# Duplicate counts of a graph attention: keys compared in PSUM and masked in one instruction, in place of a product of two SBUF matrices

**Profiler page.** The page is one execution under the profiler, slowest core; times in us unless marked ns, Lnnn a source line. Parts: engine busy times, 40 slices in busy tenths (PEclk is TensorE's granted clock), DMA queues, the critical chain, the costliest instruction groups (busy, mean ns, idle before and its releaser), DMA issues.

```text
span 3616.1 us, 67384 instructions
## 1 busy us (share of the span) xinstructions
PE 2423.3 (67%) x14044; PEld 1906.0 (53%) x14044; DVE 2491.5 (69%) x10828; ACT 1719.3 (48%) x4561; POOL 2618.6 (72%) x2966
## 2 busy tenths in 40 slices
PE   5888886888466666620019987756668875667888
PEld 3444445667355555510018865545557664556777
DVE  6777777999455555538866668873338887556898
ACT  2333325777344444411114457761116665556787
POOL 5777763767788888854457778867778883777885
PEclk9999998999777777765556579985669998555999
DMA  7355546888233333349962249982229997223998
GB/s 264 124 203 199 207 153 189 275 272 262 54 42 41 41 40 41 41 102 315 314 195 53 52 125 319 313 272 52 52 75 349 334 337 241 52 52 94 314 319 283
DMA packets 328238, 638.54 MB, mean 177 GB/s; under 512 B 61073, under 2 KB 89777, under 8 KB 321993
## 3 DMA queue, kind: packets, MB, share of 16 engines
q1 hardware_dynamic: 233406, 501.99, 41.5%
q0 software_dynamic: 90944, 133.85, 16.8%
q10 hardware_dynamic: 3786, 1.65, 0.2%
HBM read 371.35 MB, written 277.50 MB: 179 GB/s over the span
## 4 chain that ended last, share of the span: by engine, by line
POOL 21%; issue 13%; DVE 6%; DMA 6%; ACT 5%; PE 3%; SPq 1%; POOLq 0%; DVEq 0%; ACTq 0%
POOL sums L773 11%; POOL got L734 7%; POOL tidx L762 3%; DMA got<-rowsg,gidx 3%; ACT n_h L1039 3%; DVE out_stats L1703 2%; DMA got<-rows,gidx 1%; PE bank L1175 1%; PE bank L1291 1%; DVE out_mv L1710 1%; ACT out_sd L1078 1%; ACT e_h L913 1%; DVE n_t L1803 1%; ACT n_ht L1053 0%; DVE e_stats L1485 0%
## 5 line engine op out<-in xcount | busy, mean ns | idle before, releaser
L734 POOL DMA_INDIRECT got<-rows,gidx x588 | 603.2, 1026 | 239.6 <-issue 169.6
L773 POOL DMA_INDIRECT sums<-parked,tidx x588 | 593.5, 1009 | 107.1 <-POOL tidx L762 92.1
L1039 ACT ACTIVATE n_h<-ring 128x128 f32<-128x128 f32 x1176 | 482.3, 482 | 49.9 <-DVE ring L1759 44.3
L1318 PE MATMUL bank<-ring,ident 128*128 128x128 f32 x2352 | 459.1, 277 | 0.0
L1185 PE MATMUL bank<-parked 128*128 128x512 f32 x784 | 375.0, 622 | 78.4 <-DVE parked L1577 75.1
L1175 PE MATMUL bank<-ident,e_h 128*128 128x128 f32 x588 | 138.5, 380 | 393.7 <-ACT e_h L913 392.7
L787 POOL DMA_INDIRECT attsums<-ring,sidx x196 | 312.8, 1596 | 79.4 <-issue 62.3
L1318 PEld LDWEIGHTS bank<-ring,ident 128*128 128x128 f32 x2352 | 361.2, 194 | 0.0
L1469 DVE COPY gidx<-src_i 128x4 int32 (+1 forms) x225 | 43.3, 192 | 456.2 <-DMA got<-rows,gidx 213.2
L1175 PEld LDWEIGHTS bank<-ident,e_h 128*128 128x128 f32 x588 | 94.6, 191 | 440.8 <-ACT e_h L913 369.8
L1291 PE MATMUL bank<-ident,n_h 128*128 128x128 f32 x1176 | 199.1, 293 | 189.6 <-ACT n_h L1039 168.4
(11 more groups left out here) (191 smaller groups left out, 6708.4 us busy)
## 6 DMA issues: line engine op xcount, KB each, us to landing
ring<-sums SPq DMA_DIRECT2D x392, 264.0 KB
ring<-rows SPq DMA_DIRECT2D x392, 264.0 KB, 4.9
rows<-ring SPq DMA_DIRECT2D x294, 264.0 KB
ring<-attsums SPq DMA_DIRECT2D x98, 264.0 KB
rowsg<-ring SPq DMA_DIRECT2D x98, 264.0 KB
ring<-rowsg SPq DMA_DIRECT2D x98, 264.0 KB
sums<-parked SPq DMA_DIRECT2D x16, 1584.0 KB
attsums<-parked SPq DMA_DIRECT2D x16, 1584.0 KB
```

Of the source, the lines that this page charges most:

```text
L734: pool.indirect_dma_start(out=got[:, b, j, 0:width], out_offset=None, in_=table[:, :], in_offset=bass.IndirectOffsetOnAxis(ap=gidx[:, b, j ...
L773: pool.indirect_dma_start(out=sums[:, :], out_offset=bass.IndirectOffsetOnAxis(ap=tidx[:, t % 16:t % 16 + 1], axis=0), in_=parked[:, t, :] ...
L1039: last = nc.scalar.activation(n_h[:, b, k, :], x_data(phase, g)[:, k, :], ACT.Relu, bias=x_col(phase, g, k, COL_C), scale=x_col(phase, g, ...
L1318: last = nc.tensor.matmul(o, lhsT=ident[:, :], rhs=s_rows(phase, g)[:, k, 0:D], start=False, stop=(bias is None or k == K - 1))
```

**Old kernel.**

| what | value |
| --- | --- |
| time, median of 3 runs (lowest to highest) | 3622.25 us (3621.85 to 3624.84) |
| the profiled execution: its time, its span | 3617.81 us, 3616.1 us |
| busy share of the span: GpSimd (POOL) | 72% |
| VectorE (DVE) | 69% |
| TensorE matmul (PE) | 67% |
| ScalarE (ACT) | 48% |

**Task.**

```python
def _L1_gnn_ref(embeds, qW, kW, vW, rows, cols, n_nodes):   # rows = src, cols = dst
    q = (embeds[rows] @ qW).reshape(-1, H, Dh)
    k = (embeds[cols] @ kW).reshape(-1, H, Dh)
    v = (embeds[cols] @ vW).reshape(-1, H, Dh)
    expAtt = jnp.exp(jnp.clip(jnp.einsum('ehd,ehd->eh', q, k), -10.0, 10.0))
    attNorm = jax.ops.segment_sum(expAtt, rows, num_segments=n_nodes)
    att = expAtt / (attNorm[rows] + 1e-08)
    res = (att[..., None] * v).reshape(-1, D)
    return jax.ops.segment_sum(res, rows, num_segments=n_nodes)
```

**Patch.** The four reductions in `sum_rows`, which multiplied `eq` by `earlier`, are replaced by four instructions that read the spread keys from bank 7 again, compare them with the edge's key, multiply by `earlier` and sum into `dup`. TensorE's next spread into bank 7 now waits for them too, through a new semaphore, `a_dup`, which also replaces one count of VectorE's own chain.

```diff
+        a_dup = Signal(sem("a_dup"), 1, 2)
...
                 def spread_keys(r):
                     pe.wait_ge(slots_ready.sem, slots_ready.after(r, ATT * ROUNDS))
                     pe.wait_ge(a_eq.sem, a_eq.before(r, 1))
+                    pe.wait_ge(a_dup.sem, a_dup.before(r, 1))
                     for j in range(TPR):
                         last = spread((0, 1), r, j, bank[7][:, j * P:(j + 1) * P])
                     last.then_inc(a_spread.sem, 1)
...
-                own.open(7)
+                own.open(6)
...
                     for j in range(TPR):
-                        last = nc.vector.tensor_tensor_reduce(
-                            out=dup_out[:, j, :], in0=eq[:, b, j, :, :].rearrange("p a e -> p (a e)"),
-                            in1=earlier[:, j % 2, :], scale=1.0, scalar=0.0, op0=ALU.mult, op1=ALU.add,
-                            accum_out=dup[:, j:j + 1])
-                    own.mark(last)
+                        q = j // 2
+                        last = nc.vector.scalar_tensor_tensor(
+                            out=dup_out[:, j, :], in0=bank[7][:, 256 * q:256 * q + 256],
+                            scalar=src_f[:, bass.ds(r.scaled(TPR, j), 1)], in1=earlier[:, j % 2, :],
+                            op0=ALU.is_equal, op1=ALU.mult, accum_out=dup[:, j:j + 1])
+                    last.then_inc(a_dup.sem, 1)
+                    dve.wait_ge(a_dup.sem, a_dup.after(r))
                     own.wait()
```

More of the change, by code:

```diff
@@ L384, in gnn_stack_kernel @@
         credited = [counts_ready, dst_parked, rounds_landed, h_ready, turned, ht_ready, htm_ready, y_ready, scanned, msg_ready, seg_done, seg_out,
-                    a_h, a_turned, a_ht, a_qkv, a_q, a_logit, a_exp, a_res, a_sum, a_out, a_eq]
+                    a_h, a_turned, a_ht, a_qkv, a_q, a_logit, a_exp, a_res, a_sum, a_out, a_eq, a_dup]
         loaded = [Signal(sem(f"loaded{s}"), 16) for s in range(SLOTS)]
```

**Predicted.** GpSimd was taken to bound the attention's edge rounds. VectorE's extra time and the new wait were to cost nothing at the end, and less interference with the gathers to give back about 4 us: 3618 us, between 3611 and 3627.

**Outcome.** About level: a run takes 0.18% less time than it did.

The changed kernel took 3616.73 us (median of 20 runs, 3610.41 to 3625.00), the kernel before 3624.01 us beside it (median of 20, 3618.69 to 3630.18). The ratio is 0.9982, 95% interval 0.9976 to 0.9988: faster by 0.18%, or 6.5 us (3624.01 x 0.0018). The two medians lie 7.3 us apart; the ratio, which has an interval, is used from here on. The profiled execution of the changed kernel happened to be a long one, of span 3620.9 us, so the two traces are compared within the attention's rounds and not by their whole spans.

What follows compares the result with a forecast made beforehand.

Steps and rivals of the forecast that it cites:

- GpSimd bounds the rounds: Attention's edge rounds, about 948 to 1568 us: GpSimd's work and issue take 600 us of a 600 us stretch.
- VectorE's longer instruction costs nothing: Edge rounds: four instructions per round, 476 ns for 421, add some 11 us over 49 rounds; none reaches the end.
- The new wait on TensorE is met: TensorE's overwriting of bank 7: it comes some 8 us after the last multiplication, so the wait finds its count reached.
- The interference: GpSimd's gathers, slowed through SBUF by VectorE's multiplications: 27 ns times 196 gathers, 5 us, of which about 4 return.
- The way to the other side: Edge rounds: masked compares hold GpSimd up as much, 0.2 us more per round: 3632 us; slower by over 0.2%: 0.09.
- within 0.2%: Whole kernel: time changes by no more than 0.2% either way, chance 0.69; faster by more had 0.22.

**Why the prediction was right.**

**The main cause.** The kernel became 0.18% faster (6.5 us of 3624) because the instructions that count duplicates no longer read two inputs from SBUF. As long as they did, GpSimd's indirect DMAs that started while one of them ran were held up, by up to about 0.25 us, and GpSimd is what sets the pace of the attention's rounds. Putting the one operand back into SBUF, with all else of the new instruction kept but its scalar (a constant in place of the edge's key), took the gain away (3627.97 us, ratio 1.0000 to the kernel before, 3628.09 us beside it). Adding the old reductions to the changed kernel took it away as well (ratio 1.0001), and adding them with one input in PSUM did not (0.9983).

**GpSimd bounds the rounds.** The prediction read this from the groups by line: scatters, gathers and their issue filled 600 us of 600. That was right, and it is why a few hundredths of a microsecond per gather reach the end: between 960 and 1560 us the mean gather fell from 1092 to 1064 ns, and the time from the first to the last gather of the attention from 610.8 to 605.6 us.

**VectorE's longer instruction costs nothing.** It was forecast at 55 ns more each, off the path. It came out at 57 ns more (478 against 421), VectorE's busy time in the 600 us rose from 312.6 to 326.0 us, and the time did not follow. There was much more room: with four more reductions per round, each with one input in PSUM, VectorE was busy for 392 us and the kernel kept its gain.

**The new wait on TensorE is met.** Forecast from the 8 us between the last multiplication and the next spread of the keys. In the 600 us of the trace after, the weight loads of the spread, which stand first behind the wait, sat idle for 1.5 us, as before the change.

**The interference.** The prediction took the excess of the mean gather over undisturbed ones, 27 ns times 196 gathers, 5 us, and expected about 4 of them back. The gathers gave back 4.5 us: the excess went whole (1064 ns against the 1065 taken for undisturbed ones), but the attention's first 18 gathers never had it, at about 1.00 us each before and after. The accumulating scatters, which the prediction left out, gave back 0.6 us more. Together that is the 5.2 us between the first and the last gather, so the term was sized a little low.

What the prediction named only as interference through SBUF can be told more closely. In the trace before, all 35 gathers of more than 1.09 us started while a multiplication of two SBUF matrices ran. Such a gather ended about 1.00 us after the next multiplication began: it took 1.10 us with 0.10 us left until then, 1.24 with 0.23, 1.28 with 0.28. One that started at 1007.14 us, ahead of a burst that then overlapped it, took 1.05 us. So a DMA waits at its start for the VectorE instruction that is running, and then the rest of the burst no longer matters. That the delay is one remainder of an instruction and not a whole burst is read from the times in the traces; no run changed the length of the instructions to test it.

The Trainium skill, "SBUF — State Buffer", section "Who interferes with whom", says that a VectorE instruction with two SBUF inputs contends with a GpSimd instruction that reads SBUF, because its second input comes through an interface that the two engines share, and that one with at most one SBUF input, outside the two-port modes, does not. The runs agree: 1092 and 1089 ns per gather with two SBUF inputs, 1064 and 1063 with one. The same section infers that `tensor_tensor`, with two inputs in SBUF, would leave the making of descriptors alone, since that writes. The instructions here were reductions and masked compares, and the DMAs beside them were indirect ones; these were held up by up to about 0.25 us, so that inference can't be carried over to them. Whether it is the reading of their indices from SBUF that waits, no run here shows.

**The way to the other side** was that the longer masked compares, which still read the mask from SBUF and write SBUF, would hold GpSimd up as much, for 3632 us. They don't: of the 41 gathers that started while one of them ran, none took more than 1.08 us.

**What was luck.** Forecast was a gain of 4 us, a little below the interval of the measured one (4.3 to 8.7 us). The forecast time, 3618 us, came as near to the measured 3616.73 as it did in part because the kernel before took 3624.01 us in 20 executions and not the 3622.25 us of the three that the forecast started from. That the gain stayed within 0.2% isn't firm either, as the interval reaches 0.24%. Of the 6.5 us, 1.3 were not found in the attention's rounds; they are within the interval, and no trace here places them.

**What to carry to other kernels.**

Where GpSimd's indirect DMAs set the pace, look at what VectorE runs when they start: instructions with two SBUF inputs delayed them here, and taking one input from PSUM removed the delay, even though the instruction itself became longer (478 ns for 421). The price is small, about 28 ns per gather on average in the rounds, because no DMA in these traces waited for more than the one running instruction. It is found by comparing the durations of single DMAs, not in any list of waits, as it shows there neither as a wait nor as idle time. Size it as the mean of all less the mean of undisturbed ones, times the count of those that run beside such instructions, and do so for every kind of DMA: for the gathers alone that gave 5 us ahead of the change, and gathers and scatters together gave back 5.2.

**What was not expected of the hardware.**

An input in PSUM did not by itself make the VectorE instruction slower. The reductions added with an input in PSUM took 419 ns against 422 with both in SBUF, while the new masked compare, also from PSUM, took 478, as the plain compares do (476); the same masked compare from SBUF and with a constant as its scalar took 420. The prediction had put the 55 ns beside the reading of PSUM, and the price was right. But a row of the kernel before, of an instruction that also takes one input from PSUM, already spoke against PSUM as the reason (groups by line, 960 to 1560 us):

```profile
L1645 DVE TENSOR_TENSOR ring<-ring,bank 128x256 f32<-128x256 f32 x94 | 39.6, 421 | 239.3 <-ACT ring L994 239.3
```

What the two slower forms share is the scalar read per partition from a column of `src_f`; no run changed that alone, so it is the likely cause and not a shown one.
